# Joining the expert layer to the attention loops: one block, three normalisation units and a routing in two halves

## The chip, the cores and the metric

The kernel runs on one core of one Trainium2 chip. Its time is the device time of one execution in microseconds (us), and the median of several runs is given. The profile shows one execution; times in it count from its first instruction. TensorE does the matmuls, VectorE and ScalarE the work on rows, GpSimd further work on rows, and SyncE (SP) issues the transfers.

## The reference

Four sequences of 256 rows of width 256 pass through two layers. Layer 0 is a cross attention and a quantised feed-forward. Layer 1 has a self and cross attention (16 query heads, 4 key heads) and, in what the reference calls the feed-forward of layer 1, a second attention with 16 heads of 128, followed by a mixture of four experts. Its end is what the change touches:

```
h = layernorm(h) * ln2_w + ln2_b                     # 1024 rows of 256
raw  = softmax(h @ w_gate)                           # 4 experts
comb = softmax over the two largest of raw, else 0
hmid = gelu(h @ we1[e] + be1[e])                     # 256 -> 256, each expert
eout = hmid @ we2[e] + be2[e]
out  = residual + sum_e comb[:, e] * eout[e]
```

All four experts are computed for all rows, and `comb` weighs them. Results are float32.

## The kernel before

The rows are held as eight tiles of 128. Matmuls of float32 accuracy are done as three float16 passes over a high and a low part, so nearly every operand is cut in two: ScalarE writes the high part, another engine subtracts it from the full value to get the low part.

The program is a list of parts. Each part is one block, in which each engine has its own written order of instructions, with semaphore waits between engines; at a part's end the semaphores are cleared and all engines meet at a barrier. `layer1_attentions` holds two loops of 16 groups, each group four heads of one sequence; `layer1_moe` is a part of its own behind it.

In the second loop, `f_slots(n, first, last)` writes down one group's four slots on each engine. A head's chain runs over the engines: `f_score` (TensorE), `f_row_max` (VectorE), `f_exponent` (ScalarE), `f_row_inv` (VectorE), `f_prob_norm` (ScalarE), `f_prob_turn` (TensorE), `f_prob_copy` (ScalarE), `f_attend` (TensorE), `f_out_hi` (ScalarE), `f_out_lo` (VectorE), `f_out_project` (TensorE). Slot `j` holds the row maximum of head `j + 1` and the `f_out_lo` of head `j`. The last group, N - 1, has no projections of a next group in it. Behind a group, `f_group_out` (ScalarE) takes its sum out of PSUM and `f_residual` (GpSimd) adds it to `h`.

`layer1_moe` first normalises all eight tiles on all engines: statistics, the root on GpSimd, `ln_apply`, 16 transposes (`ln_turn`), the high part on ScalarE and the low part on VectorE, in two groups of four tiles. Then the gate's 48 small matmuls write 32 logits a row, `route` takes 17 steps on VectorE with two exponentials of ScalarE between them, and a table load changes ScalarE from Exp to Gelu. The experts are eight units `u`: half of the rows `u // 4`, expert `u % 4`. Each has `expert_up` (12 matmuls of 512 columns), `hidden` (two gelus and a copy on ScalarE), the low part on GpSimd, `expert_down` (24 matmuls of 256 columns, one PSUM bank for each of four tiles), and on VectorE the bias rows (`x += comb * bias`) and the sums (`x += comb * PSUM`). Four units of `expert_up` run ahead of `expert_down`. A tile of `expert_down` waits until the sum of the unit before has emptied its bank.

Of the kernel before, what the change touches and what calls it, by code (L numbers as in the profile page):

```python
# [21 lines left out]
P = 128  # L22
# [751 lines left out]
def layer1_attentions(nc, m):  # L774
# [79 lines left out]

    def heads(n):
        return (n % G) * G

    with nc.Block() as block:

        @block.sync  # L860
        def _(sp):
# [36 lines left out]
            with nc.allow_non_contiguous_dma(reason="feature vectors, one number per partition"):  # L898
                for dst, k in ((m.fcols[:, 22:24], "ln2_w"), (m.fcols[:, 24:26], "ln2_b")):
# [4 lines left out]
                             m.io["L1_ffn_w_gate"].rearrange("(c p) e -> p c e", p=P)).then_inc(s_moe, 16)  # L904
            sp.wait_ge(s_moe, 64)

        @block.tensor
        def _(pe):
# [211 lines left out]

            def f_slots(n, first, last):
# [95 lines left out]
            f_out_project(N - 1, 3)  # L1217

        @block.scalar
        def _(act):  # L1220
# [71 lines left out]
            def out_hi(n, j):  # L1292
                k = 4 * n + j
                act.wait_ge(s["o"], k + 1)
                done(act, s["wo"], k - 1)
                nc.scalar.activation(m.oT[:, j % 2, 0], ps_o, ACT.Copy).then_inc(s["ohi"], 1)

# [84 lines left out]
            def f_slots(n, first, last):  # L1382
                for j in range(4):
# [8 lines left out]
                    f_out_hi(n, j)  # L1392
                    if j == 0 and not first:
# [76 lines left out]
            f_slots(N - 1, False, True)  # L1470
            f_group_out(N - 1)

        @block.vector
        def _(dve):
# [159 lines left out]
            def f_slots(n, first, last):  # L1634
                for j in range(4):
# [8 lines left out]
                    f_out_lo(n, j)  # L1644
                    if n == 1 and j % 2:
                        f_stats(3, j // 2)
                    if n == 2 and j == 1:
                        f_var(3)

# [111 lines left out]
            dve.wait_ge(f["x"], N - G + 1)  # L1761
            m.ln_row_stats(m.h, EARLY, f_stats_next)

        @block.gpsimd
        def _(pool):
# [26 lines left out]
            def split_piece(n, j):  # L1792
# [17 lines left out]
                nc.gpsimd.tensor_tensor(lo, full, hi, ALU.subtract).then_inc(s["wlo"], 1)  # L1810

# [62 lines left out]
            def f_slots(n, first, last):  # L1874
                for j in range(4):
# [15 lines left out]
                    if j == 3 and n >= G and n % G == 0:  # L1891
                        f_join_streams(n // G - 1)

# [71 lines left out]
            f_residual(N - 1)  # L1965


def layer1_moe(nc, m):


    x, xn, hT, sem, bank, psf = m.x, m.xn, m.hT, m.sem, m.bank, m.psf
    tiles = list(range(NT))
    ln = m.ln_sems("m1")
    ln_gain, ln_shift, up_bias = m.fcols[:, 22:24], m.fcols[:, 24:26], m.fcols[:, 26:34]
    w_up = m.w_xq_moe[:, :, 0:2048].rearrange("p a (e c i) -> p a e c i", e=E, c=C)
    w_down = m.w_xq_moe[:, :, 2048:4096].rearrange("p a (e c d) -> p a e c d", e=E, c=C)
    gate32 = m.fcols[:, 34:42]
    gate = m.scratch[:, 16:32].rearrange("p (a c e) -> p a c e", a=2, c=C)
    down_bias = m.scratch32[:, 16:1040].rearrange("p (e d) -> p e d", e=E)
    AHEAD = 4  # L1980
    hid = [m.scratch32[:, 1040 + 1024 * p:2064 + 1024 * p].rearrange("p (c n) -> p c n", c=C) for p in range(AHEAD)]
    hid_pair = [m.scratch[:, 10272 + 2048 * p:12320 + 2048 * p].rearrange("p (a c n) -> p a c n", a=2, c=C)
                for p in range(AHEAD)]
    r = m.scratch32[:, 9240:9240 + 6 * 32].rearrange("p (k t e) -> p k t e", k=6, t=NT)
    logit, raw, rank, tmp, comb = (r[:, i] for i in range(5))
    beats, ties = (m.scratch32[:, 9432 + 128 * i:9560 + 128 * i].rearrange("p (t i j) -> p t i j", t=NT, i=E)
                   for i in range(2))
    earlier = m.scratch32[:, 9688:9704].rearrange("p (i j) -> p i j", i=E)
    s_order = sem("m1_order")
    tmax, tsum = m.small[:, 0:8], m.small[:, 8:16]  # L1990
    s_bias, gate_hi, gate_lo, gated = (sem("m1_" + k) for k in ("bias", "gate_hi", "gate_lo", "gated"))
# [209 lines left out]
```

## Time and profile before

| | |
|---|---|
| median of 3 runs | 697.89 us (696.50 to 698.77) |
| the profiled execution | 696.67 us |
| its span, first to last instruction | 694.9 us |
| busy: TensorE, VectorE, ScalarE, GpSimd | 617.0, 614.7, 547.2, 506.9 us |
| mean granted TensorE clock | 0.960 of full speed |

A row of the timeline gives the start, the duration, the engine, the line and the operation, what it writes from what it reads, its shape and how many instructions are merged; in brackets stands how long the engine had been idle and who ended that. A row of a view by line gives the count, the busy time and the mean duration in nanoseconds. A row of windows gives the length, the busy time and instructions of PE, PEld, DVE, ACT and POOL, the granted clock, the share of the DMA engines and GB/s.

### The profile page before, as it was taken

How to read it: one execution, taken by the hardware profiler on the slowest of the kernel's cores; microseconds unless marked ns; L12 is line 12 of the kernel's file. 1: busy time of each engine (PE TensorE's matmuls, PEld its weight loads, DVE VectorE, ACT ScalarE, POOL GpSimd, SP SyncE). 2: the span in 40 equal slices, each digit the busy share in tenths (PEclk: the TensorE clock that was granted, in tenths of full speed). 3: DMA queues.
4: the chain of work that ended last, by engine and by line, in shares of the span. 5: the costliest groups of instructions: out<-in, count | busy, mean ns of one | idle time of the engine just before them, and what ended most of it. 6: DMA issues, size and time to landing. Idle time of an engine off the chain costs nothing. (4 is left out here: it accounts for less than half of the span.)

```text
span 694.9 us, 18780 instructions
## 1 busy us (share of the span) xinstructions
PE 617.0 (89%) x6069; PEld 543.8 (78%) x6069; DVE 614.7 (88%) x1916; ACT 547.2 (79%) x1500; POOL 506.9 (73%) x613
## 2 busy tenths in 40 slices
PE   2545689999999999999889999999999999985996
PEld 1343589999999999988678888999999999973465
DVE  4988889999999999998879999999999999975587
ACT  5970598888888888889877889888888888883741
POOL 3573767777777777898766888888888888883441
PEclk9755999999999999999999999999999999998999
DMA  8501201111111111111100000000000000001001
GB/s 307 176 21 38 18 17 32 32 35 36 35 32 32 33 33 32 33 33 31 32 25 9 9 10 9 9 10 9 9 9 11 8 9 9 9 10 32 1 26 36
DMA packets 36480, 22.55 MB, mean 32 GB/s; under 512 B 10912, under 2 KB 34592, under 8 KB 36128
## 3 DMA queue, kind: packets, MB, share of 16 engines
q1 hardware_dynamic: 36384, 21.35, 10.7%
q8 instruction: 50, 0.82, 0.5%
q14 instruction: 46, 0.38, 0.2%
HBM read 20.29 MB, written 1.05 MB: 31 GB/s over the span
## 5 line engine op out<-in xcount | busy, mean ns | idle before, releaser
L1603 DVE SCALAR_TENSOR_TENSOR rope_b<-ps,small,const 64x256 f32<-64x256 f32 x256 | 123.7, 483 | 8.2
L1832 POOL TENSOR_TENSOR rope_a<-rope_a,rope_b 128x512 f32<-128x512 f32 x64 | 81.3, 1271 | 30.9 <-DVE rope_b L1603 30.2
L1052 PE MATMUL ps<-hT,w_fqkv 128*128 128x256 f16 x768 | 94.3, 273 | 0.0
L1839 POOL TENSOR_TENSOR qkT<-rope_a,qkT 128x512 f16<-128x512 f32 x64 | 74.2, 1159 | 10.9 <-ACT qkT L1337 9.9
L1052 PEld LDWEIGHTS ps<-hT,w_fqkv 128*128 128x128 f16 x768 | 75.1, 98 | 8.0
L1355 ACT ACTIVATE prob<-prob,inv_sum 128x128 f32<-128x128 f32 (+1 forms) x128 | 51.3, 448 | 34.5 <-DVE inv_sum L1625 34.5
L1008 PE MATMUL ps<-probT,vpair 128*128 128x128 f16 (+1 forms) x768 | 63.5, 232 | 4.7 <-DVE oT L1559 4.7
L1540 DVE CUSTOM_DVE_ANT_0 prob<-ps,mask,small 128x192 f32<-128x192 f32 (+1 forms) x128 | 56.6, 480 | 11.7 <-issue 11.2
L1265 ACT ACTIVATE prob<-prob,neg_max 128x192 f32<-128x192 f32 (+1 forms) x128 | 64.0, 501 | 3.5 <-DVE neg_max L1540 3.4
L1790 POOL TENSOR_TENSOR rope_b<-rope_b,qk_raw 128x512 f32<-128x512 f32 x32 | 40.6, 1269 | 34.5 <-DVE qk_raw L1515 34.4
L1008 PEld LDWEIGHTS ps<-probT,vpair 128*128 128x128 f16 x768 | 55.7, 98 | 9.4 <-issue 6.1
L1274 ACT ACTIVATE prob<-prob,inv_sum 128x192 f32<-128x192 f32 (+1 forms) x128 | 57.9, 500 | 5.0 <-DVE inv_sum L1548 4.4
L1346 ACT ACTIVATE prob<-prob,neg_max 128x128 f32<-128x128 f32 (+1 forms) x128 | 57.1, 450 | 5.2 <-DVE neg_max L1616 5.0
L1599 DVE SCALAR_TENSOR_TENSOR rope_a<-ps,small,const 128x256 f32<-128x256 f32 x128 | 60.7, 474 | 0.0
L1100 PE MATMUL ps<-probT,vpair 128*128 128x256 f32 (+1 forms) x256 | 53.8, 333 | 3.9 <-ACT probT L1364 3.8
L1281 ACT ACTIVATE probT<-ps 128x512 f16<-128x512 f32 x64 | 38.2, 597 | 23.7 <-PE ps L994 22.1
L981 PE MATMUL ps<-kT,qkT 128*128 128x192 f16 (+1 forms) x576 | 52.9, 237 | 1.6 <-DVE qkT L1528 1.6
L1115 PE MATMUL ps<-w_fo,oT 128*128 128x256 f16 x384 | 52.4, 273 | 0.4 <-DVE oT L1630 0.4
L1023 PE MATMUL ps<-w_xo,oT 128*128 128x256 f16 x384 | 52.4, 273 | 0.0
L1067 PE MATMUL ps<-w_fqkv,hT 128*128 128x256 f16 x384 | 52.1, 273 | 0.0
L949 PE MATMUL ps<-w_xq_moe,hT 128*128 128x256 f16 x384 | 51.9, 273 | 0.1
L1100 PEld LDWEIGHTS ps<-probT,vpair 128*128 128x128 f32 x256 | 43.5, 190 | 10.5 <-ACT probT L1364 5.9
(243 smaller groups left out, 1818.7 us busy)
## 6 DMA issues: line engine op xcount, KB each, us to landing
w_fo<-in_L_xattn_wq SPq DMA_DIRECT2D x2, 1024.0 KB, 10.1
w_fo<-in_L_xattn_wo SPq DMA_DIRECT2D x2, 1024.0 KB, 5.5
piece<-in_L_ffn_wq SPq DMA_DIRECT2D x16, 128.0 KB, 2.2
piece<-in_L_ffn_wk SPq DMA_DIRECT2D x16, 128.0 KB, 2.2
piece<-in_L_ffn_wv SPq DMA_DIRECT2D x16, 128.0 KB, 2.2
piece<-in_L_ffn_wo SPq DMA_DIRECT2D x16, 128.0 KB, 2.0
piece<-in_L_ffn_we SPq DMA_DIRECT2D x32, 64.0 KB, 1.9
x<-in_x SPq DMA_DIRECT2D x2, 512.0 KB, 6.6
```

The source lines that it names most:

```text
L981: last = nc.tensor.matmul(bank(2, at, at + w_), m.qkT[:, j // 2, a, q0:q0 + P], m.kT[:, n % 2, w, k0:k0 + w_], start=(i == 0), stop=(i == ...
L1008: last = nc.tensor.matmul(ps_o[:, o0:o0 + w_], m.vpair[:, n % 2, a, t], m.probT[:, j % 2, w, p0:p0 + w_], start=(t == 2 and i == 0), stop= ...
L1052: last = nc.tensor.matmul(bank(j % 2, 256 * i, 256 * i + 256), m.w_fqkv[:, w, c, i, bass.ds(h * HD, HD)], hT[:, a, c, bass.ds(b * S, S)], ...
L1100: last = nc.tensor.matmul(bank(7, o0, o0 + w_), vbuf[j // 2][:, t, j % 2], probT[:, j % 2, p0:p0 + w_], start=(t == 0), stop=(t == 1), ski ...
L1265: nc.scalar.activation(m.prob[:, j % 2, a0:a1], m.prob[:, j % 2, a0:a1], ACT.Exp, bias=m.neg_max[:, j % 2, t:t + 1], scale=-1.0, accum_out ...
L1274: nc.scalar.activation(m.prob[:, j % 2, a0:a1], m.prob[:, j % 2, a0:a1], ACT.Copy, scale=m.inv_sum[:, j % 2, t:t + 1]).then_inc(s["norm"], 1)
L1346: nc.scalar.activation(m.prob[:, j % 2, a0:a1], m.prob[:, j % 2, a0:a1], ACT.Exp, scale=-1.0, bias=m.neg_max[:, j % 2, t:t + 1], accum_out ...
L1540: nc.vector.tensor_tensor_reduce(m.prob[:, j % 2, a0:a1], bank(2, a0, a1), m.mask[:, a0:a1], rq[:, j, t:t + 1], 3e38, ALU.add, ALU.min, m. ...
L1599: nc.vector.scalar_tensor_tensor(out=rope_a[:, j % 2, cols], in0=bank(j % 2)[:, cols], scalar=f_bias[:, i, h:h + 1], in1=cosT, op0=ALU.add ...
L1603: nc.vector.scalar_tensor_tensor(out=rope_b[to, j % 2, cols], in0=bank(j % 2)[of, cols], scalar=f_bias[of, i, h:h + 1], in1=sinT[of], op0= ...
L1832: nc.gpsimd.tensor_tensor(rope_a[:, j % 2], rope_a[:, j % 2], rope_b[:, j % 2], ALU.add).then_inc(f["rope"], 1)
L1839: nc.gpsimd.tensor_tensor(m.qkT[:, j % 2, 1], rope_a[:, j % 2], m.qkT[:, j % 2, 0], ALU.subtract).then_inc(f["qlo"], 1)
```

## The change

The two parts become one, `layer1_loops_and_experts`, and the barrier between them goes. The normalisation is cut into three units: tiles 0 to 3 (complete once the second sequence's groups are done), tiles 4 and 5, and tiles 6 and 7, which need the last group. What it does on each engine:

- the statistics, the roots, the rows and the transposes of unit 0, the statistics of unit 1 and the cast of the gate are written into the slots of the last group;
- the low parts of the normalised rows move from VectorE to GpSimd (`g_lo`), and ScalarE writes every full value (`g_hi` with `full`);
- the routing is done for one half of the rows at a time, 17 steps each. The second half's gate stands on TensorE behind `expert_down(1)`, its routing on VectorE behind the sums of expert 1, and its two exponentials on ScalarE behind `hidden(4)`, between two further table loads;
- unit 2 is turned by TensorE behind `expert_up(3)`, and `expert_down(0)` waits until its high parts and full values are out of PSUM, since they lie in a bank that `expert_down` writes;
- the bias rows of some units are written ahead of the sums of earlier ones.

The core of the diff, engine by engine:

```diff
+    units = ((0, 1, 2, 3), (4, 5), (6, 7))
+    unit_psum = [[bank(2), bank(6)], [bank(6, 0, 256), bank(6, 256, 512)], [bank(7, 0, 256), bank(7, 256, 512)]]
```

SyncE, behind the loads of the loops:

```diff
+            sp.wait_ge(f["qk"], 4 * N)
+            sp.wait_ge(f["v"], 2 * N)
+            sp.dma_start(down_bias, m.io["L1_ffn_be2"].rearrange("e d -> (e d)").partition_broadcast(P).rearrange(
+                "p (e d) -> p e d", e=E)).then_inc(g["bias"], 16)
+            for T in tiles:
+                sp.wait_ge(g["added"], summed_rows(T // 4 * E + E - 1, T % 4))
+                sp.dma_start(m.out.rearrange("b (t p) d -> p (b t) d", p=P)[:, T], x[:, T]).then_inc(g["stored"], 16)
```

TensorE, the gate of one half, in `f_slots`, and behind the last group:

```diff
+            def gate_logits(half):
+                pe.wait_ge(g["gate_lo"], 1)
+                pe.wait_ge(g["lo"], 2 * half + 2)
+                for t in range(4):
+                    T = 4 * half + t
+                    for c in range(C):
+                        for i, (a, w) in enumerate(PASSES):
+                            last = nc.tensor.matmul(bank(4, E * t, E * t + E), hT[:, a, c, P * T:P * T + P], gate[:, w, c],
+                                                    start=(c == 0 and i == 0), stop=(c == C - 1 and i == 2))
+                last.then_inc(g["gated"], 1)
...
                     f_prob_turn(n, j)
+                    if last and j == 2:
+                        pe.wait_ge(f["hi"], 4 * B)
+                        pe.wait_ge(f["vcopy"], 2 * N)
+                        g_turn(0)
...
             f_out_project(N - 1, 3)
+            pe.wait_ge(g["hi"], 4)
+            g_turn(1)
...
+            gate_logits(0)
...
+            expert_up(0)
...
+            expert_up(1)
+            expert_up(2)
+            expert_up(3)
...
+            g_turn(2)
+            pe.wait_ge(g["route"], 2)
+            pe.wait_ge(g["hi"], 12)
...
+            expert_down(0)
+            expert_down(1)
+            pe.wait_ge(g["added"], summed_rows(1, 0))
+            gate_logits(1)
+            expert_up(4)
+            expert_up(5)
+            expert_down(2)
+            expert_up(6)
+            expert_down(3)
+            expert_up(7)
+            for u in range(E, 2 * E):
+                expert_down(u)
```

ScalarE:

```diff
+                    if last and j == 3:
+                        g_hi(0, 1, False)
                     f_out_hi(n, j)
+                    if last and j == 2:
...
+                        nc.scalar.activation(gate[:, 0].rearrange("p c e -> p (c e)"), gate32, ACT.Copy,
+                                             scale=WS).then_inc(g["gate_hi"], 1)
+                        g_hi(0, 0, False)
+                        g_hi(0, 0, True)
...
+            g_hi(0, 1, True)
             f_group_out(N - 1)
+            for c in range(C):
+                g_hi(1, c, False)
+                g_hi(1, c, True)
+            route_exps(0, 0)
+            route_exps(0, 1)
+            nc.scalar.preload_act_table(ACT.Gelu)
+            for u in range(AHEAD):
+                hidden(u)
+            for c in range(C):
+                g_hi(2, c, False)
+                g_hi(2, c, True)
+            hidden(4)
+            nc.scalar.preload_act_table(ACT.Exp)
+            route_exps(1, 0)
+            route_exps(1, 1)
+            nc.scalar.preload_act_table(ACT.Gelu)
+            for u in range(5, 2 * E):
+                hidden(u)
```

VectorE:

```diff
                     f_out_lo(n, j)
+                    if last and j == 0:
+                        g_stats(0)
+                        g_var(0)
+                    if last and j == 1:
+                        g_rows(0)
+                        g_stats(1)
+                    if last and j == 2:
+                        g_var(1)
+                        dve.wait_ge(g["gate_hi"], 1)
+                        nc.vector.scalar_tensor_tensor(out=gate[:, 1].rearrange("p c e -> p (c e)"), in0=gate32, scalar=WS,
+                                                       in1=gate[:, 0].rearrange("p c e -> p (c e)"), op0=ALU.mult,
+                                                       op1=ALU.subtract).then_inc(g["gate_lo"], 1)
...
-            dve.wait_ge(f["x"], N - G + 1)
-            m.ln_row_stats(m.h, EARLY, f_stats_next)
+            g_rows(1)
+            route(0)
+            g_rows(2)
+            dve.wait_ge(g["ready"], 1)
+            dve.wait_ge(g["bias"], 16)
+            bias_rows(0)
+            bias_rows(1)
+            expert_rows(0)
+            bias_rows(2)
+            expert_rows(1)
+            route(1)
+            bias_rows(3)
+            bias_rows(4)
+            expert_rows(2)
+            bias_rows(5)
+            expert_rows(3)
+            bias_rows(6)
+            expert_rows(4)
+            bias_rows(7)
+            expert_rows(5)
+            expert_rows(6)
+            expert_rows(7)
```

GpSimd:

```diff
+                    if last and j == 1:
+                        g_root(0)
+                    if last and j == 2:
...
+                        g_root(1)
+                    if last and j == 3:
+                        g_lo(0, 0)
+                        g_lo(0, 1)
...
             f_residual(N - 1)
+            g_lo(1)
+            pool.wait_ge(f["x"], N + 1)
+            nc.gpsimd.tensor_tensor(x[:, NT - 2:NT], x[:, NT - 2:NT], h_[:, NT - 2:NT], ALU.add).then_inc(g["ready"], 1)
+            g_root(2)
+            hidden_lo(0)
+            hidden_lo(1)
+            g_lo(2)
+            for u in range(2, 2 * E):
+                hidden_lo(u)
```

`g_stats`, `g_var`, `g_root`, `g_rows`, `g_turn`, `g_hi` and `g_lo` are the steps of the normalisation for one unit; `route(0)` has the statistics and the variance of unit 2 between its steps 2 and 3 and behind its step 7. `hidden`, `hidden_lo`, `expert_up` and `expert_down` are those of the old part.

## Rows read from the trace of the kernel before

**Rows 1.** Windows of the expert stretch: length, busy PE, PEld, DVE, ACT, POOL, clock, DMA.
```profile
652.40:684.60 32.20, 31.41 (x217) 21.05 (x218) 23.96 (x46) 17.36 (x22) 17.25 (x8) 1.00 0.05 17
```

**Rows 2.** Timeline of the last attention group, VectorE and ScalarE.
```profile
622.24 0.48 DVE L1630 SCALAR_TENSOR_TENSOR oT<-ps,fcols,oT 128x256 f16<-128x256 f32 x1 [1.23 <-ACT oT L1373]
...
622.65 0.28 DVE L1616 CUSTOM_DVE_ANT_0 prob<-ps,const 128x128 f32<-128x128 f32 x1
...
629.62 0.49 ACT L1364 ACTIVATE probT<-ps 128x384 f32<-128x384 f32 x1 [0.28 <-PE ps L1091]
...
631.63 0.48 DVE L1630 SCALAR_TENSOR_TENSOR oT<-ps,fcols,oT 128x256 f16<-128x256 f32 x1 [1.77 <-ACT oT L1373]
...
632.03 2.05 DVE L174 BATCH_NORM_STATS2 stats<-h 128x6 f32<-128x256 f32 x6
```

**Rows 3.** Timeline of the expert part, start to first `expert_down`, all engines.
```profile
636.44 0.62 DVE L185 BATCH_NORM_AGGREGATE meanvar<-stats 128x2 f32<-128x6 f32 x4 [2.36 <-PEq L312]
...
638.39 2.68 DVE L202 TENSOR_SCALAR xn<-h,meanvar,rstd 128x256 f32<-128x256 f32 x8
...
638.87 3.55 PE L211 MATMUL ps<-const,xn 128*128 128x128 f32 x16 [5.87 <-DVE xn L202]
...
640.88 1.45 ACT L225 ACTIVATE hT<-ps,fcols 128x512 f16<-128x512 f32 x2 [4.25 <-PE ps L211]
...
644.05 0.74 PE L2074 MATMUL ps<-w_fqkv,hT 128*128 128x4 f16 x24 [1.63 <-DVE hT L246]
...
647.23 0.19 DVE L2136 TENSOR_REDUCE small<-ps 128x8 f32<-128x32 f32 x1 [1.15 <-PE ps L2074]
...
649.76 1.28 ACT L2109 ACT_TABLE_LOAD   x1
...
651.05 1.26 ACT L2098 ACTIVATE w_fqkv<-ps,fcols 128x512 f32<-128x512 f32 x2
...
652.26 1.67 DVE L2171 SCALAR_TENSOR_TENSOR x<-w_fqkv,x 128x256 f32<-128x256 f32 x4
...
653.31 1.25 ACT L2098 ACTIVATE w_fqkv<-ps,fcols 128x512 f32<-128x512 f32 x2
...
657.57 2.78 PE L2059 MATMUL ps<-w_xq_moe,w_fqkv 128*128 128x256 f16 x24
```

**Rows 4.** View by line and form, 618 to 695, ScalarE and GpSimd.
```profile
L2098 ACT ACTIVATE w_fqkv<-ps,fcols 128x512 f32<-128x512 f32 x16 | 10.5, 681 | 10.4 <-POOL w_fqkv L2030 6.6 <-PE ps L2043 3.8
...
L2103 ACT ACTIVATE w_fqkv<-w_fqkv 128x1024 f16<-128x1024 f32 x8 | 8.5, 1057 | 0.3
...
L2030 POOL TENSOR_TENSOR w_fqkv<-w_fqkv 128x1024 f16<-128x1024 f32 x8 | 17.2, 2164 | 16.4 <-ACT w_fqkv L2103 16.2
```

**Rows 5.** Timeline, VectorE beside GpSimd: in the experts, and before the loops.
```profile
670.04 2.13 POOL L2030 TENSOR_TENSOR w_fqkv<-w_fqkv 128x1024 f16<-128x1024 f32 x1 [3.08 <-ACT w_fqkv L2103]
...
671.21 1.24 DVE L2171 SCALAR_TENSOR_TENSOR x<-w_fqkv,x 128x256 f32<-128x256 f32 x1
...
72.65 1.18 POOL L1941 TENSOR_TENSOR mask<-mask,const 128x128 f32<-128x128 f32 x2
...
72.98 1.40 DVE L1727 SCALAR_TENSOR_TENSOR tab_sin<-rope_a,const 128x128 f32<-128x128 f32 x4
...
74.31 0.48 DVE L1727 SCALAR_TENSOR_TENSOR rope_a<-rope_a,const 128x128 f32<-128x128 f32 x2
```

**Rows 6.** Windows of half a microsecond; behind the five busy times stands the granted clock.
```profile
635.00:635.50 0.50, 0.00 (x0) 0.00 (x0) 0.00 (x0) 0.00 (x0) 0.00 (x0) 0.83 0.00 0
...
642.00:642.50 0.50, 0.42 (x3) 0.14 (x1) 0.50 (x1) 0.50 (x2) 0.00 (x0) 0.84 0.00 0
```

**Rows 7.** Chain that ended last: start, duration, engine, tile, line, instructions.
```profile
657.73 2.62 PE ps L2059 x24
...
660.35 2.59 PE ps L2043 x12
...
691.14 0.79 DVE x L2178 x2
```

More of the change, by code:

```diff
@@ new lines, in layer1_loops_and_experts @@
+    unit_full = [[raw_halves[:, 0], raw_halves[:, 1]], [m.qk_raw[:, 0, 0], m.qk_raw[:, 0, 1]],
+                 [m.qk_raw[:, 1, 0], m.qk_raw[:, 1, 1]]]
+    g = {k: sem("m1_" + k) for k in (
+        "stats", "var", "eps", "root", "rows", "turned", "hi", "lo", "bias", "gate_hi", "gate_lo", "gated", "route", "exp",
+        "ready", "order", "up", "gelu", "hid_hi", "hid_lo", "down", "added", "stored")}
+    up_bias, gate32 = m.fcols[:, 26:34], m.fcols[:, 34:42]
+    gain2, shift2 = m.fcols[:, 22:24], m.fcols[:, 24:26]
@@ new lines, in expert_up @@
+            def expert_up(u):
+                half, e = u // E, u % E
+                pe.wait_ge(g["lo"], 2 * half + 2)
+                if u >= 2:
+                    pe.wait_ge(g["gelu"], 2 * (u - 1))
+                for ic in range(2):
+                    for c in range(C):
+                        for i, (a, w) in enumerate(PASSES):
+                            last = nc.tensor.matmul(bank(2 * (u % 2) + ic), w_up[:, a, e, c, ic * P:(ic + 1) * P],
+                                                    hT[:, w, c, 512 * half:512 * half + 512],
+                                                    start=(c == 0 and i == 0), stop=(c == C - 1 and i == 2))
+                    last.then_inc(g["up"], 1)
@@ new lines, in latest, with bias_rows @@
+            def latest(half, before):
+                return max([n for (_kind, u), n in rank_of.items() if u // E == half and n < before], default=-1)
+            def bias_rows(u):
+                half, e = u // E, u % E
+                for t in range(4):
+                    T = 4 * half + t
+                    at = latest(half, rank_of["bias", u])
+                    if at >= 0:
+                        dve.wait_ge(g["added"], at + t + 1)
+                    nc.vector.scalar_tensor_tensor(out=x[:, T], in0=down_bias[:, e], scalar=comb[:, T, e:e + 1],
+                                                   in1=x[:, T], op0=ALU.mult, op1=ALU.add).then_inc(g["added"], 1)
@@ new lines, in expert_rows @@
+            def expert_rows(u):
+                half, e = u // E, u % E
+                for t in range(4):
+                    T = 4 * half + t
+                    dve.wait_ge(g["down"], 4 * u + t + 1)
+                    dve.wait_ge(g["added"], latest(half, rank_of["sum", u]) + t + 1)
+                    nc.vector.scalar_tensor_tensor(out=x[:, T], in0=bank(4 + t, 0, 256), scalar=logit[:, T, e:e + 1],
+                                                   in1=x[:, T], op0=ALU.mult, op1=ALU.add).then_inc(g["added"], 1)
@@ L2183 @@
-PARTS = (layer0_attention, layer0_ffn, layer1_attentions, layer1_moe)
+            g_lo(1)
[7 more added lines that the diff above has]
+                hidden_lo(u)
+PARTS = (layer0_attention, layer0_ffn, layer1_loops_and_experts)
 def kernel(**inputs):
```

354 lines of the change are left out of this document (172 added, 182 removed).

## The prediction

> **What bounds the kernel now.** I read three views in this order: the stages by window, the timeline of the last attention group and the expert part, and the chain that ended last. In the windows the reader is to see that from 652.4 to 684.6 TensorE is busy 31.41 of 32.2 us [rows 1]: there the experts run at TensorE's pace. What can be won lies ahead of that, and what can be lost is any hole cut into it. The timeline shows where the front ends: the last group's `f_out_lo` starts at 631.63 [rows 2], the first gelu at 651.05 and the first `expert_down` at 657.57 [rows 3]. From there the chain is one row after another of 12 matmuls in 2.59 (`expert_up`) or 24 in 2.62 (`expert_down`), and the last sum ends at 691.14 + 0.79 = 691.93 [rows 7]. So: 631.63 → 651.05 (19.4) → 657.57 (6.5) → 691.93 (34.4). I work out the same marks for the changed kernel. Behind the last sum lie 2.97 us to the span's end (694.9) and 1.77 more to the execution's 696.67; both stay. The runs' median, 697.89, is 1.2 above this execution.
>
> **The last group gets longer.** VectorE works in the order written. `f_row_max` of the next head stands directly behind `f_out_lo` (622.24 + 0.48, next at 622.65 [rows 2]), and the same happens one head later: in this group each head's chain passes through that point, so what is put there lies on the path although VectorE idles elsewhere.
> - Head 0: four statistics (six took 2.05, so 0.34 each) and four aggregations with the epsilon (0.62 and about 0.2): 1.4 + 0.85 = **+2.25** [rows 2, 3].
> - Head 1: four `g_rows` tiles (eight took 2.68) and two statistics: 1.35 + 0.7 = **+2.05** [rows 2, 3].
> - Head 2, ScalarE: the gate's cast and two 128x512 activations (two took 1.45), 1.7 together, ahead of `f_prob_copy`, which today waits 0.28: **+1.45** [rows 2, 3].
> - Eight transposes on TensorE and the third activation fall into waits that the two terms above open, and cost nothing; without that cover they would add about 1.5 and 0.7 [rows 3].
>
> The last `f_out_lo` so starts at 631.63 + 5.75 = 637.4.
>
> **From there to the first gelu.** The barrier between the blocks and the whole normalisation ahead of the first expert are gone. What remains: `g_rows(1)`, two tiles, 0.7; four transposes (sixteen took 3.55 at half clock; I take 0.7); the gate's 24 matmuls, 0.74; four `g_hi` activations of half the width (between 1.45 and 2.9 by the full width's 0.73 each, I take 1.7, the pace of a pipelined half); routing steps of 0.2 each with two short exponentials; a table load of 1.28 [rows 3]. In order: TensorE ends `f_out_project` at 638.75, turns until 639.45, gates until 640.2; ScalarE is through `g_hi(1)` at 641.2 and the first exponential at 641.5; five steps and the second exponential end at 643.0; behind the load the first gelu starts at 644.3.
>
> That leaves the collisions between GpSimd and VectorE. A bias row of 128x256 takes 0.42 alone (four in 1.67 [rows 3]). The one that starts at 671.21 lasts 1.24: GpSimd's subtraction runs from 670.04 to 672.17, and the bias row ends 0.28 behind it [rows 5]. The table products at 72.98 show the same inside a stream: four took 1.40 beside GpSimd's two mask sums, two later ones 0.48 [rows 5]; so GpSimd gets in between two operations of a stream. Where a two-input operation meets a GpSimd one I let it wait. The second `g_rows(1)` tile then waits for `g_lo(0, 1)`, and two routing products wait for `g_lo(1)` and for the sum that makes `ready` (each about half of the 2.16 of a 128x1024 subtraction, an estimate [rows 4]): 2.3 in all. The first gelu starts at **646.6**, 4.4 earlier than today (bounds 644.3 and 647.2).
>
> **To the first `expert_down`.** New is the wait of TensorE for `hi` 12, which is `g_hi(2)`. On ScalarE it is queued behind `hidden(0)` to `hidden(3)`: four times two gelus and a copy (starts at 651.05 and 653.31 today, 2.25 a piece [rows 3], 9.1 in all), then four activations, 1.7. TensorE has done expert_up 0 to 3 long before. So 646.6 + 10.85 = **657.45**, where it was 657.57: the front's whole gain is gone here, and TensorE has idled some 3.7 us.
>
> **The second half's routing in the middle.** Marks from that `expert_down(0)` on:
> - `gate_logits(1)` overwrites bank 4, so it waits for the first tile of `expert_rows(1)`, behind `bias_rows(2)`. GpSimd has `g_lo(2)` and two subtractions queued up by the same wait, 1.16 + 2 x 2.15 = 5.45; then four bias rows and one sum: **7.65** (5.4 without collision). Gate 0.75 and `expert_up(4)` 2.6: it ends at 11.0.
> - Behind `expert_up(4)`: the last gelu 0.65, its copy 1.1, the Exp table 1.3, the exponential 0.3, five steps 1.1, a port wait of 0.15, ten more steps 2.4: **7.0** [rows 3, 4]. VectorE stands in `route(1)` all that time, and behind it are queued `bias_rows(3)` and `(4)`, eight operations, 3.3, and then `expert_rows(2)`, which frees the banks of `expert_down(3)`. `hidden_lo(5)` and `hidden_lo(6)` are ready 8.5 and 10.9 behind `expert_up(4)`, both before the eight are done, and take 2.15 each: 7.0 + 3.3 + 4.3 = **14.6** (10.3 without). TensorE has only `expert_up(5)`, `expert_down(2)` and `expert_up(6)`, 7.8, to fill it.
> - Then the first sum 0.5, five `expert_down` and one `expert_up`, 15.65, a wait of 0.8 for `bias_rows(7)` behind `hidden_lo(7)`, and the last sums 0.7: **17.7** (16.9 without) [rows 7].
>
> Together 11.0 + 14.6 + 17.7 = 43.3 against 34.4 today; without a collision 8.8 + 10.3 + 16.9 = 36.0. The `down_bias` load moves ahead of the group's end, long before `bias_rows(0)` needs it; it and the eight stores lie beside this work, and SP has nothing else queued.
>
> The granted clock: today it drops inside 635.0 to 635.5, less than 4 us behind the group's last `f_out_lo`, and is back inside 642.0 to 642.5, 3.3 us after TensorE started again at 638.87 [rows 2, 3, 6]. The 7 us hole ahead of `expert_down(3)` should do the same: 3.3 us at half rate lose **1.6**. The hole ahead of `expert_down(0)` too, but there the 7.65 is VectorE's and hides it.
>
> The Trainium skill (ScalarE: Activation LUTs, What ACT_TABLE_LOAD costs) speaks against this change: each switch of set costs a load of 1.28 and a drain of 1.38. In this trace the load stands at 649.76 and the gelu starts 0.01 after its end [rows 3], so I see no drain; by the page the one added load on the path would make the sum 1.4 more.
>
> **The sum.** 646.6 + 10.85 + 43.3 + 1.6 = 702.35 for the last sum, against 691.93: +10.4. On the execution's 696.67 that is 707.1; on the median it would be 708.3. I forecast **707**.
>
> **The rivals.**
> 1. *The collisions cost nothing* (chance 0.12, the other side). Should VectorE hold the port through a stream of bias rows, so that GpSimd waits, all terms in brackets hold: first gelu 644.3, + 10.85 + 36.0 = 691.15, or 0.8 below today, and 697 with the median; with the clock's 1.6, 698.7. It decides from where the collisions cost less than 2 us in all. For it: VectorE idles in between, and the stream is back to back. Against: rows 5. The Trainium skill (SBUF — State Buffer, Who interferes with whom) has whoever issues first hold the pair for one whole instruction; by that rule, GpSimd gets its turn between two, and rows 5 agree.
> 2. *Half of them cost* (0.25). If only the eight bias rows escape, or only one of the two subtractions lands, the sum loses 2 to 5 us: 702 to 705.
> 3. *The additions in the last group hide* (0.05). If ScalarE or TensorE, not VectorE, set the head's pace, 4.3 us come off: 702.7. Rows 2 speak against it, since `f_row_max` follows `f_out_lo` at once.
> 4. *More holes* (0.08): a clock that falls at `expert_down(0)` too and isn't hidden: +1.6, 709.
>
> The forecast itself holds 0.5. With a third of rival 1 going below 695.8 by small errors of mine, faster by over 0.3% (about 2 us, what a measurement of this kernel can tell from no change) has 0.04, within it 0.10, slower 0.86. The range, 700 to 711, leaves out most of rival 1 below, and 4 us of errors above.
>
> **What would show it.** In the changed trace: the last group's `f_row_max` 2.2 and 4.3 us late; the first gelu about 4 us earlier than today; the first `expert_down` within 1 us of 657.5, with TensorE idle ahead of it on ScalarE's `g_hi(2)`; a hole of 5 to 7 us ahead of `expert_down(3)`, ended by VectorE; bias rows of over 1 us beside GpSimd; two more table loads of 1.28; 43 us from the first `expert_down` to the last sum. It is wrong if that stretch is near 36, which means that the collisions are off the path, or if the first gelu comes before 644, which means that the last group didn't stretch.

## The result, and the profile after

The changed kernel takes 706.95 us (median of 4 runs, 706.11 to 708.08) against 698.11 for the kernel before beside it: a ratio of 1.0131, 95% interval 1.0107 to 1.0155, so 8.8 us slower. The profiled executions are 707.57 and 696.67. Of the 10.9 us between these two, 9.8 lie in the stretches of the table; 0.7 lie ahead of them and 0.4 behind the last sum (5.16 instead of 4.74). The prediction held the end constant, and why it grew is not shown.

The same marks as in the prediction, each stretch from one mark to the next, in us:

| stretch | before | forecast | after |
|---|---|---|---|
| last group, its first `f_out_lo` to its last | 9.39 | 15.1 | 14.62 |
| to the first gelu | 19.42 | 9.2 | 8.81 |
| to the first `expert_down` | 6.52 | 10.85 | 11.00 |
| to the last sum's end | 34.36 | 44.9 | 45.05 |
| sum | 69.69 | 80.1 | 79.48 |

The timeline of the changed kernel, VectorE and ScalarE, from the last group to the first gelu (to be set beside [rows 2, 3]):

```profile
622.93 0.48 DVE L1828 SCALAR_TENSOR_TENSOR oT<-ps,fcols,oT 128x256 f16<-128x256 f32 x1 [1.23 <-ACT oT L1542]
623.33 1.40 DVE L1864 BATCH_NORM_STATS2 stats<-h 128x6 f32<-128x256 f32 x4
...
625.36 0.28 DVE L1814 CUSTOM_DVE_ANT_0 prob<-ps,const 128x128 f32<-128x128 f32 x1
...
628.84 1.37 DVE L1881 TENSOR_SCALAR xn<-h,meanvar,rstd 128x256 f32<-128x256 f32 x4
...
637.55 0.48 DVE L1828 SCALAR_TENSOR_TENSOR oT<-ps,fcols,oT 128x256 f16<-128x256 f32 x1 [2.51 <-ACT oT L1542]
637.95 1.62 DVE L1881 TENSOR_SCALAR xn<-h,meanvar,rstd 128x256 f32<-128x256 f32 x2
...
643.82 0.98 DVE L1910 TENSOR_TENSOR w_fqkv<-w_fqkv,small 128x16 f32<-128x16 f32 x1
...
645.07 1.28 ACT L1657 ACT_TABLE_LOAD   x1
646.36 1.26 ACT L1460 ACTIVATE w_fqkv<-ps,fcols 128x512 f32<-128x512 f32 x2
```

`f_row_max` (line 1814), which stood 0.41 behind the start of `f_out_lo`, now stands 2.43 behind it, with the statistics in between. The group has grown by 5.2. Behind it the work to the first gelu is more than halved, so the gelu comes 4.7 earlier than before.

The timeline of the experts (to be set beside [rows 3, 5, 7]); where rows of two engines overlap in time they are to be read side by side:

```profile
656.70 0.57 ACT L1441 ACTIVATE qk_raw<-ps,fcols 128x256 f32<-128x256 f32 x1
...
657.36 8.26 PE L1218 MATMUL ps<-w_xq_moe,w_fqkv 128*128 128x256 f16 x48 [3.81 <-issue]
...
658.45 4.20 POOL L2159 TENSOR_TENSOR w_fqkv<-w_fqkv 128x1024 f16<-128x1024 f32 x2
...
661.40 0.48 DVE L1951 SCALAR_TENSOR_TENSOR x<-ps,w_fqkv,x 128x256 f32<-128x256 f32 x1 [0.80 <-PE ps L1218]
...
663.08 1.66 DVE L1941 SCALAR_TENSOR_TENSOR x<-w_fqkv,x 128x256 f32<-128x256 f32 x4
...
665.46 0.74 PE L1185 MATMUL ps<-w_fqkv,hT 128*128 128x4 f16 x24
...
675.63 6.99 DVE L1941 SCALAR_TENSOR_TENSOR x<-w_fqkv,x 128x256 f32<-128x256 f32 x8
...
677.26 4.69 POOL L2159 TENSOR_TENSOR w_fqkv<-w_fqkv 128x1024 f16<-128x1024 f32 x2 [4.43 <-ACT w_fqkv L1465]
...
682.55 1.65 DVE L1951 SCALAR_TENSOR_TENSOR x<-ps,w_fqkv,x 128x256 f32<-128x256 f32 x4
...
683.17 4.71 PE L1218 MATMUL ps<-w_xq_moe,w_fqkv 128*128 128x256 f16 x24 [6.56 <-DVE x L1951]
...
701.93 0.48 DVE L1951 SCALAR_TENSOR_TENSOR x<-ps,w_fqkv,x 128x256 f32<-128x256 f32 x1 [0.17 <-PE ps L1218]
```

Two holes are cut into TensorE's row: 3.81 ahead of `expert_down(0)`, which ends when ScalarE's last `g_hi(2)` does, and 6.56 ahead of `expert_down(3)`, which ends with VectorE's sum of expert 2. Behind both holes the matmuls run at half the clock: the sums of `expert_down(0)` come 1.28 apart (0.48 and a wait of 0.80), and `expert_down(3)` takes 4.71 where the same row takes 2.78 at full clock [rows 3]. The windows show the granted clock as the last number but two:

```profile
646.36:657.36 11.00, 5.78 (x28) 2.81 (x29) 8.61 (x16) 10.77 (x16) 4.54 (x3) 0.96 0.00 0
657.36:665.46 8.10, 8.10 (x49) 6.04 (x50) 4.23 (x11) 0.00 (x0) 5.29 (x3) 0.64 0.01 2
...
668.80:682.55 13.75, 7.81 (x49) 4.49 (x46) 9.78 (x24) 9.27 (x12) 6.81 (x3) 0.92 0.00 0
...
663.00:663.50 0.50, 0.50 (x6) 0.36 (x5) 0.50 (x3) 0.00 (x0) 0.00 (x0) 0.75 0.00 0
...
687.00:687.50 0.50, 0.50 (x6) 0.41 (x5) 0.30 (x1) 0.00 (x0) 0.00 (x0) 0.86 0.77 256
```

In the front of the experts ScalarE is busy 10.77 of 11.00 us, and TensorE 5.78. Where TensorE was busy 31.41 of 32.2 us before [rows 1], it is busy 7.81 of 13.75 in the stretch that the second routing was written into. The clock is back at full inside 663.0 to 663.5 and 687.0 to 687.5, 5.9 and 4.0 us after TensorE's restart.

### The profile page after: what moved, and what is told of

Read it like the earlier page. It is cut to its first block, busy times and chain, and to the rows that moved or that the text cites. A ratio compares the mean times of both kernels' runs of the same rounds, so it can differ in the third digit from the quotient of the medians.

```text
span 705.8 us, 18806 instructions
## 1 busy us (share of the span) xinstructions
PE 622.0 (88%) x6069; PEld 546.4 (77%) x6069; DVE 619.1 (88%) x1928; ACT 552.2 (78%) x1510; POOL 512.1 (73%) x618
## 4 chain that ended last, share of the span: by engine, by line
DVE 48%; issue 16%; PE 14%; ACT 8%; POOL 3%; DVEq 1%; ACTq 0%; POOLq 0%
DVE rope_b L1801 11%; DVE rope_a L1797 5%; ACT prob L1401 4%; DVE prob L1738 3%; DVE rope_b L1712 3%; PE ps L1218 3%; DVE qk_raw L1713 3%; DVE prob L1814 3%; PE ps L1098 2%; DVE oT L1828 2%; DVE xn L1691 2%; PE ps L1146 2%; PE ps L1198 1%; DVE probT L1751 1%; DVE oT L1757 1%
## 5 line engine op out<-in xcount | busy, mean ns | idle before, releaser
L2189 POOL TENSOR_TENSOR qkT<-rope_a,qkT 128x512 f16<-128x512 f32 x64 | 74.2, 1159 | 10.9 <-ACT qkT L1506 9.6
```

Of the source, the lines that this page charges most:

```text
L2189: nc.gpsimd.tensor_tensor(m.qkT[:, j % 2, 1], rope_a[:, j % 2], m.qkT[:, j % 2, 0], ALU.subtract).then_inc(f["qlo"], 1)
```

## The experiments

My theory: the loss is three things one behind the other, the place of the added work in the last group, ScalarE's queue ahead of the first `expert_down`, and VectorE's bias rows queued ahead of sums that TensorE waits for, made long by GpSimd. The rivals: VectorE's total work sets the time in any order; collisions cost nothing; the half clock alone makes the loss.

The profiles start the last group at up to 2.3 us different times, so each profile is read from the last group's first `f_out_lo` to the last sum's end; the medians and ratios are those of the timed runs. A profile shows one execution: that of the changed kernel lies 0.6 us above its median, that of F 1.6 and those of B and I 1.4 below, that of G 1.3 and that of H 2.1 above. Where the two gains differ, both are given.

| kernel | last group | first gelu | first down | last sum | sum | median, ratio to before |
|---|---|---|---|---|---|---|
| before | 9.39 | 19.42 | 6.52 | 34.36 | 69.69 | |
| changed | 14.62 | 8.81 | 11.00 | 45.05 | 79.48 | 706.95, 1.0131 |
| A sums first | 14.50 | 8.81 | 11.00 | 42.50 | 76.81 | 705.32, 1.0103 (1.0088 to 1.0118) |
| B unit 2 early | 14.41 | 8.81 | 7.02 | 46.00 | 76.24 | 705.79, 1.0109 (1.0094 to 1.0124) |
| C = A + B | 14.63 | 8.81 | 7.02 | 43.33 | 73.79 | 701.86, 1.0054 (1.0039 to 1.0069) |
| D clock kept | 14.26 | 8.80 | 10.96 | 44.00 | 78.02 | 706.53, 1.0113 (1.0086 to 1.0140) |
| E one operand in PSUM | 14.33 | 8.81 | 11.00 | 39.77 | 73.91 | 702.70, 1.0056 (1.0035 to 1.0076) |
| F holes of the last group | 11.94 | 8.06 | 11.00 | 44.98 | 75.98 | 704.39, 1.0080 (1.0057 to 1.0102) |
| G = C + F | 11.21 | 8.03 | 7.02 | 44.52 | 70.78 | 698.55, 1.0001 (0.9983 to 1.0019) |
| H = B + F, first bias on TensorE | 11.89 | 8.30 | 7.02 | 42.76 | 69.97 | 696.84, 0.9965 (0.9947 to 0.9983) |
| I = H, sums ahead of bias | 11.97 | 8.08 | 7.02 | 37.58 | 64.65 | 693.36, 0.9923 (0.9909 to 0.9937) |
| J = I, all bias on TensorE | 11.98 | 8.04 | 7.03 | 39.59 | 66.64 | 695.06, 0.9962 (0.9948 to 0.9975) |

### A. The sums ahead of the bias rows

```diff
 def route(half):
...
                 if half == 0:
                     g_stats(2)
+                else:
+                    bias_rows(3)
...
             route(1)
-            bias_rows(3)
-            bias_rows(4)
             expert_rows(2)
+            bias_rows(4)
             bias_rows(5)
```

> The change with another order on VectorE in the second half's routing: `bias_rows(3)` stands inside `route(1)`, where VectorE waits 5.6 us for ScalarE's exponential, and `expert_rows(2)` follows directly behind `route(1)`, ahead of `bias_rows(4)` and `bias_rows(5)`. Theory (the eight bias rows queued ahead of `expert_rows(2)` are what keeps `expert_down(3)` waiting 6.6 us, and the half clock behind that wait is its consequence): `expert_rows(2)` begins at about 675.6 instead of 682.6, TensorE has no hole ahead of `expert_down(3)`, that group runs in 2.6 us instead of 4.7; but bias rows 4 and 5 then stand ahead of the third sums, so that a wait of about 3 us comes back one group later and `expert_down(4)` begins near 684.7 instead of 690.3. Net 5 to 6.5 us less than the changed kernel, about 701. Rival (VectorE's and GpSimd's rows together set the second half, in whatever order they stand): 0 to 2 us less.

Timeline, VectorE, GpSimd and TensorE:

```profile
675.15 1.66 DVE L1953 SCALAR_TENSOR_TENSOR x<-ps,w_fqkv,x 128x256 f32<-128x256 f32 x4
676.73 8.89 DVE L1943 SCALAR_TENSOR_TENSOR x<-w_fqkv,x 128x256 f32<-128x256 f32 x8
676.78 4.68 POOL L2160 TENSOR_TENSOR w_fqkv<-w_fqkv 128x1024 f16<-128x1024 f32 x2 [4.44 <-PE ps L1218]
...
683.23 2.12 POOL L2160 TENSOR_TENSOR w_fqkv<-w_fqkv 128x1024 f16<-128x1024 f32 x1 [1.76 <-ACT w_fqkv L1465]
...
686.17 13.56 PE L1218 MATMUL ps<-w_xq_moe,w_fqkv 128*128 128x256 f16 x96 [4.83 <-DVE x L1953]
```

The hole ahead of `expert_down(3)` is gone, as expected. But bias rows 4 and 5, now next in line, take 8.89 rather than 3.3, since all three of GpSimd's remaining `hidden_lo` fall beside them, and TensorE waits 4.83 one unit later, with half the clock behind it. Of 5 to 6.5 us 2.7 came in the profile and 1.6 in the median. The hole was where the theory had put it, but its size was wrong, and by the median the gain also fits the rival's 0 to 2 us; A alone does not decide between them.

### B and C. Unit 2 ahead of the third gelu, and both edits

```diff
             expert_up(2)
-            expert_up(3)
...
             g_turn(2)
+            expert_up(3)
...
-            for u in range(AHEAD):
-                hidden(u)
+            hidden(0)
+            hidden(1)
             for c in range(C):
                 g_hi(2, c, False)
                 g_hi(2, c, True)
+            hidden(2)
+            hidden(3)
```

> The change with the last two tiles' normalisation taken ahead of the gelus: `g_turn(2)` stands before `expert_up(3)` on TensorE, and ScalarE's four `g_hi(2)` between `hidden(1)` and `hidden(2)` instead of behind `hidden(3)`. Theory (the first `expert_down` waits 3.8 us for ScalarE's queue alone, and it then runs at half clock because of that pause): `expert_down(0)` begins at about 653.6 instead of 657.4, right behind `expert_up(3)`, at full clock in 2.6 us instead of 5.3; the sums of it then wait for the eight bias rows, which end at 655.2, and `bias_rows(2)` meets GpSimd's `hidden_lo(2)` and pays about 1.5 for it; `gate_logits(1)` at 660 to 661 instead of 665.5, and everything behind it earlier by the same. 4.5 to 5.5 us less than the changed kernel. Rival (the sums' rows and their collisions are next in line, so that the earlier start only lengthens the wait behind it): 1 to 3 us less. If the half clock were due to the pattern of `expert_down` and not to the pause, the group would still take 5.3 us and the gain be under 3.

> Both edits together: `bias_rows(3)` inside `route(1)` with the sums of expert 2 directly behind it, and `g_hi(2)` ahead of `hidden(2)`. Theory: the two waits are independent of one another, so the gains add: 9 to 12 us less than the changed kernel, 695 to 698, on a level with the kernel before, with the 5.8 us of the last attention group still paid. Rival (one shared limit behind both, VectorE's rows): no more than the larger of the two alone.

Timeline of B:

```profile
648.07 9.79 DVE L1943 SCALAR_TENSOR_TENSOR x<-w_fqkv,x 128x256 f32<-128x256 f32 x8
...
653.18 1.34 POOL L2149 TENSOR_TENSOR hT<-qk_raw,hT 128x512 f16<-128x512 f32 x1
653.28 2.78 PE L1218 MATMUL ps<-w_xq_moe,w_fqkv 128*128 128x256 f16 x24
655.14 4.70 POOL L2161 TENSOR_TENSOR w_fqkv<-w_fqkv 128x1024 f16<-128x1024 f32 x2 [0.63 <-ACT w_fqkv L1465]
...
657.78 1.65 DVE L1953 SCALAR_TENSOR_TENSOR x<-ps,w_fqkv,x 128x256 f32<-128x256 f32 x4
...
658.40 2.78 PE L1218 MATMUL ps<-w_xq_moe,w_fqkv 128*128 128x256 f16 x24 [2.33 <-DVE x L1953]
```

`expert_down(0)` starts at 653.28 and is done at full clock, so its 3.8 were ScalarE's queue and its half clock came from the pause. But GpSimd's `g_lo(2)` and `hidden_lo(2)` moved up too, and the eight bias rows ahead of the first sums grew from 7.00 to 9.79: `expert_down(1)` waits 2.33. 3.2 us came in the profile and 1.2 in the median, where 4.5 to 5.5 were expected: this is what the rival had said, a longer wait behind the earlier start. Both edits together give 5.7 and 5.1, about half of the size expected. In the profile the two gains add (2.7 + 3.2); by the medians the two together give more than the sum (1.6 + 1.2), so the rival (no more than the larger of the two alone) is excluded.

### D. The clock kept up

16 and 24 matmuls that nobody reads ahead of `expert_down(0)` and `expert_down(3)`:

```diff
             pe.wait_ge(g["route"], 2)
+            spin(4, 0, 16)
...
             expert_up(6)
+            pe.wait_ge(g["gelu"], 12)
+            spin(3, 5, 24)
             expert_down(3)
```

> The change with matmuls that nobody reads put into TensorE's two waits: 16 of 512 columns ahead of the wait of `expert_down(0)` and 24 ahead of `expert_down(3)`, into PSUM banks that are free there. Nothing else moves; the waits end when they did. Theory (the pause lowers the clock, and the half clock alone makes `expert_down(0)` and `expert_down(3)` take 5.3 and 4.7 us where 2.6 is the length at full clock): both take 2.6; `gate_logits(1)` 2.6 earlier, and about 1.7 of the second group's 2.1 reach the end: 4 to 4.7 us less than the changed kernel. Rival (these groups are slow for another reason, as rows that are written while they are read): both keep their length, time unchanged, or up to 1 us longer where the added matmuls end late.

Timeline, and one window:

```profile
657.47 5.41 PE L1223 MATMUL ps<-w_xq_moe,w_fqkv 128*128 128x256 f16 x48 [0.32 <-ACT qk_raw L1449]
658.60 4.21 POOL L2167 TENSOR_TENSOR w_fqkv<-w_fqkv 128x1024 f16<-128x1024 f32 x2
660.70 3.58 DVE L1949 SCALAR_TENSOR_TENSOR x<-w_fqkv,x 128x256 f32<-128x256 f32 x4
...
664.73 0.75 PE L1185 MATMUL ps<-w_fqkv,hT 128*128 128x4 f16 x24 [1.85 <-DVE x L1959]
665.35 7.03 PE L1198 MATMUL ps<-hT,w_xq_moe 128*128 128x512 f16 x24
```

```profile
666.00:668.00 2.00, 2.00 (x6) 0.73 (x5) 0.14 (x1) 0.00 (x0) 0.00 (x0) 0.50 0.00 0
```

Both groups ran at full clock, so the pause was the cause of their length. Yet the gain is 1.5 in the profile and 0.4 in the median, which the intervals of the two ratios do not tell from none, where 4 to 4.7 were expected: with sums that come early, `bias_rows(2)` stands beside GpSimd and takes 3.58, not 1.66, and the gate's matmuls start 7.26 behind `expert_down(0)`, not 8.10. Then the clock fell anyway, inside `expert_up(4)` and `(5)`, which took 7.03 for 5.34. The half clock and the collision stand in for one another; that the clock alone makes the loss is refuted, since with 1.5 gained and 1.7 still lost to the clock (7.03 against 5.34) 6.6 of the 9.8 us remain.

### E. One operand of eight bias rows out of SBUF

```diff
+                    first = down_bias[:, e]
+                    if u in (3, 4):
+                        dve.wait_ge(g["down"], 4 * 2 + t + 1)
+                        first = bank(4 + t, 0, 256)
-                    nc.vector.scalar_tensor_tensor(out=x[:, T], in0=down_bias[:, e], scalar=comb[:, T, e:e + 1],
+                    nc.vector.scalar_tensor_tensor(out=x[:, T], in0=first, scalar=comb[:, T, e:e + 1],
```

> The change with the first operand of `bias_rows(3)` and `bias_rows(4)` taken from PSUM (the result of the third `expert_down`, which lies there) instead of from SBUF; the bias of these two units is left out and a product of other values added in its place. Same instructions, sizes and order, one SBUF operand fewer. Theory (the rows take 6.99 for eight instead of 3.3 because both of their inputs lie in SBUF while GpSimd's `hidden_lo` reads SBUF too): the eight take 3.3 to 3.6, `expert_rows(2)` begins about 3.5 earlier, the wait ahead of `expert_down(3)` falls from 6.6 to about 3; 3 to 4.5 us less than the changed kernel. Rival (the eight are slow for their own number or for their waits on the rows before them, not for GpSimd): 6.5 to 7 again, time unchanged.

The kernel leaves out the bias of these two units. First the changed kernel's slow rows seen singly, then the experiment's eight (timeline, GpSimd and VectorE):

```profile
677.26 2.43 POOL L2159 TENSOR_TENSOR w_fqkv<-w_fqkv 128x1024 f16<-128x1024 f32 x1 [4.43 <-ACT w_fqkv L1465]
677.62 2.35 DVE L1941 SCALAR_TENSOR_TENSOR x<-w_fqkv,x 128x256 f32<-128x256 f32 x1
...
679.89 2.33 DVE L1941 SCALAR_TENSOR_TENSOR x<-w_fqkv,x 128x256 f32<-128x256 f32 x1
```

```profile
675.00 3.23 DVE L1945 SCALAR_TENSOR_TENSOR x<-ps,w_fqkv,x 128x256 f32<-128x256 f32 x8
676.63 4.36 POOL L2163 TENSOR_TENSOR w_fqkv<-w_fqkv 128x1024 f16<-128x1024 f32 x2 [4.44 <-ACT w_fqkv L1465]
678.14 1.65 DVE L1955 SCALAR_TENSOR_TENSOR x<-ps,w_fqkv,x 128x256 f32<-128x256 f32 x4
678.76 4.05 PE L1218 MATMUL ps<-w_xq_moe,w_fqkv 128*128 128x256 f16 x24 [2.79 <-POOL w_fqkv L2163]
```

In the changed kernel two of the eight rows last 2.35 and 2.33 and the others 0.48: each of the two starts just behind the start of a `hidden_lo` and ends 0.27 to 0.28 behind its end. With one operand in PSUM the same eight take 3.23, the last half of them beside `hidden_lo`. From the first of the eight to the sums it is 3.14 instead of 6.92, the hole is 2.79, and 5.6 us come off in the profile, 4.3 in the median (3 to 4.5 were expected); about 1.1 of the 5.6 lies ahead of the routing, where the clock came back sooner in this execution. (The row names GpSimd as what ended the hole; a releaser is inferred, and the first sum, which frees the bank, ends at 678.62, 0.14 ahead of the matmul.) Collisions are real and on the path; the rival that they cost nothing is refuted.

### F and G. The last group's waits, and the three edits together

```diff
+                    if last and j == 1:
+                        g_stats(0, (3,))
+                        g_var(0)
+                    if last and j == 2:
+                        g_rows(0)
                     if not (last and j == 3):
                         f_row_inv(n + (j + 1) // 4, (j + 1) % 4)
...
-                    f_out_lo(n, j)
                     if last and j == 0:
-                        g_stats(0)
-                        g_var(0)
+                        g_stats(0, (0, 1, 2))
                     if last and j == 1:
-                        g_rows(0)
                         g_stats(1)
                     if last and j == 2:
                         g_var(1)
+                    f_out_lo(n, j)
```

with `g_turn(0)` behind `f_attend` and `f_out_project`, and three of the four `g_hi(0)` behind `f_prob_copy(3)`.

> The change with the same normalisation work in the last attention group, but put where its engines wait anyhow: three statistics ahead of `f_out_lo(0)`, the fourth and the variance ahead of `f_row_inv(2)`, the statistics of the next two tiles ahead of `f_out_lo(1)`, `g_rows(0)` ahead of `f_row_inv(3)`; `g_turn(0)` behind the attention matmuls of that step, and three of ScalarE's four `g_hi(0)` behind `f_prob_copy(3)`. Theory (the 5.2 to 5.9 us by which the last group grew are the place of the added work in each queue, not its amount): the last `f_out_lo` near 632.5 instead of 637.6, first gelu near 641.5, and as everything behind it is one chain, 4 to 5 us less than the changed kernel. Rival (the group is limited by the sum of its work on VectorE, or the gain is spent on the next wait behind it): 0 to 2 us less.

> Three edits in one: the normalisation in the waits of the last group, `g_hi(2)` ahead of `hidden(2)`, and `bias_rows(3)` inside `route(1)` with the sums of expert 2 directly behind it. Theory (the three losses of the change stand one behind the other and add): the two later edits gave 5 us, the first one 4 to 5 more: 696.5 to 698.5, on a level with the kernel before or 1 us below it, although the rows of bias and the sums are still more than 10 us longer behind the first expert_down than before. Rival (a gain ahead of the gelus is spent in the wait for the bias rows): 700 to 702.

Timeline of F:

```profile
621.61 0.48 DVE L1828 SCALAR_TENSOR_TENSOR oT<-ps,fcols,oT 128x256 f16<-128x256 f32 x1 [0.26 <-ACT oT L1542]
...
626.52 2.37 DVE L1885 TENSOR_SCALAR xn<-h,meanvar,rstd 128x256 f32<-128x256 f32 x4
...
633.55 0.48 DVE L1828 SCALAR_TENSOR_TENSOR oT<-ps,fcols,oT 128x256 f16<-128x256 f32 x1 [2.80 <-ACT oT L1542]
```

The same work in other places of the same queues: the group takes 11.94 instead of 14.62, and the gain reaches the end (3.5 in the profile, 2.6 in the median; 4 to 5 were expected). The other half of the 5.2 stays: the four `g_rows` now meet GpSimd's residual and take 2.37, not 1.37, and stand ahead of `f_row_inv(3)`. With the two later edits the kernel is level with the one before (698.55 against 698.84). So three placements account for nearly the whole loss, 8.7 of 9.8 us in the profile and all of it in the median. VectorE has the same instructions in G as in the changed kernel, so the rival that its total work sets the time in any order is refuted.

### H, I, J. The bias on TensorE

```diff
+                    if u < E:
...
+                        for a in range(2):
+                            nc.tensor.matmul(down_bank(u, t), mean_row, bias_pair[:, a, e], start=(a == 0), stop=False)
...
             expert_rows(2)
-            bias_rows(4)
             expert_rows(3)
+            bias_rows(4)
             bias_rows(5)
-            bias_rows(6)
             expert_rows(4)
-            bias_rows(7)
+            bias_rows(6)
             expert_rows(5)
+            bias_rows(7)
```

The first hunk is H (with B's and F's edits, and the first half's bias rows gone from VectorE), the second is what I does to it, and J has `u < 2 * E` and no bias row at all.

> As the one with three edits, but `bias_rows` of the first half is done away with: the output bias of each expert, scaled and split into two fp16 parts, is added by two more matmuls per tile (128x256, a constant stationary tile) in `expert_down(0)` to `expert_down(3)`, so that VectorE has sums alone in the middle, and bias rows only for the second half, behind the routing. The split costs one ScalarE and one VectorE instruction of 128x1024. Theory (what is left of the change's loss is bias rows that stand ahead of sums while GpSimd works in SBUF): no hole is left between the first and the last expert_down but short ones; first expert_down near 649, 4 units of 3.5 us, 4 groups of 2.6 for expert_up, 4 of 2.6 for the second half, 0.7 for the gate: last sum 36 to 39 us after it, 686 to 688, so 690 to 693 us in all, below the kernel before. Rival (the chain of the second routing, or ScalarE's gelus and GpSimd's `hidden_lo` of about 2.2 each, takes the place of the rows): 694 to 697.

> As the one with the first half's bias on TensorE, but VectorE's order in the second half is sums of expert 3, then bias rows 4 and 5, sums 4, bias 6, sums 5, bias 7, sums 6 and 7 (before: bias 4 stood ahead of the sums of expert 3, met GpSimd's two `hidden_lo` and took 5.42 instead of 1.66, and TensorE waited 3.6 us for it, ahead of the fifth expert_down, with half the clock behind the wait). Theory (each bias row queued ahead of a sum that is due costs TensorE a wait and then clock): the fifth expert_down begins right behind `expert_up(7)`, at about 676 instead of 682.2, and the last four groups then take 2.62 each at full clock: last sum at 687 to 688.5 instead of 693.6, 5 to 6.5 us less than that kernel, 691 to 692. Rival (VectorE's 3.3 us of bias and sums for each unit against TensorE's 2.62 then set the tail, and the bias rows meet GpSimd's last `hidden_lo`): 1 to 3 us less, 694 to 696.

> As the one before, but the bias of the second half is on TensorE too, so that VectorE has no bias row at all: 8 more matmuls of 128x256 in each of the last four expert_down, 0.87 us each by what they took in the first half. Theory (with the sums ahead, TensorE alone sets the tail): 4 x 0.87 = 3.5 us longer from the fifth expert_down to the end, so 2.5 to 3.5 us more than the kernel beside it. Rival (VectorE's bias rows still set the tail there): the same time or less than the kernel beside it.

Timeline of H:

```profile
669.59 5.42 DVE L1957 SCALAR_TENSOR_TENSOR x<-w_fqkv,x 128x256 f32<-128x256 f32 x4
669.64 4.69 POOL L2175 TENSOR_TENSOR w_fqkv<-w_fqkv 128x1024 f16<-128x1024 f32 x2 [4.44 <-ACT w_fqkv L1473]
...
682.15 10.94 PE L1226 MATMUL ps<-w_xq_moe,w_fqkv 128*128 128x256 f16 x72 [3.59 <-DVE x L1968]
```

and of I:

```profile
667.97 4.37 POOL L2175 TENSOR_TENSOR w_fqkv<-w_fqkv 128x1024 f16<-128x1024 f32 x2 [4.44 <-ACT w_fqkv L1473]
...
672.12 3.27 DVE L1957 SCALAR_TENSOR_TENSOR x<-w_fqkv,x 128x256 f32<-128x256 f32 x8
...
674.11 5.40 PE L1226 MATMUL ps<-w_xq_moe,w_fqkv 128*128 128x256 f16 x48
680.30 2.78 PE L1226 MATMUL ps<-w_xq_moe,w_fqkv 128*128 128x256 f16 x24 [0.79 <-DVE x L1968]
```

H missed its forecast (690 to 693) by 4 us: one unit of bias rows left ahead of the sums of expert 3 met both `hidden_lo` (5.42 for 1.66) and opened the hole again. I moves that unit and those of experts 6 and 7 behind the sums: there is no hole ahead of the fifth `expert_down`, and eight bias rows take 3.27, since GpSimd is nearly through when they start (667.97 + 4.37 against 672.12). I takes 3.5 us less than H by the medians, 2.9 by the ratios and 5.3 in the profile (5 to 6.5 were expected), and 0.9923 of the kernel before (1.4 us above the forecast's upper end). It is the fastest of all. J is 1.7 us slower than I (2.0 in the profile; 2.5 to 3.5 were expected): in the tail, with the sums ahead, TensorE is the bound, and I's waits for bias rows, 0.79 and 0.37, are cheaper than the matmuls that replace them.

## Why the prediction was right, and where a step failed

- **The last group.** Forecast +5.75, measured +5.23. From one `f_out_lo` to the next the three steps grew by 1.87, 2.20 and 1.16, where 2.25, 2.05 and 1.45 were forecast. Not foreseen: the clock fell in this group too (granted clock 0.50 from 630.0 to 635.5; TensorE had been idle from 628.65 to 630.37), and the eight transposes took 1.94, where they take 1.06 in F at full clock. ScalarE's added work and TensorE's `f_prob_turn(3)` at half clock end within 0.02 us of each other (635.53 and 635.51), so the profile does not show which of the two set the third step.
- **To the first gelu.** Forecast 9.2, measured 8.81. The collisions charged there are seen: 1.62 for two `g_rows(1)`, 0.98 for a routing product whose like takes 0.17.
- **To the first expert_down.** Forecast 10.85, measured 11.00; B showed that ScalarE's queue is the cause.
- **From the first expert_down to the gate.** Forecast 7.65, measured 8.10. The size held, the step failed. The prediction had `bias_rows(2)` wait for GpSimd, and wrote of the clock's fall that "there the 7.65 is VectorE's and hides it". The reverse happened: the clock fell, the sums came 1.28 apart, and by the time VectorE reached `bias_rows(2)` GpSimd was through, so these rows took 1.66 with no collision. D, with the clock kept, brought the collision that the prediction had charged (3.58, and 7.26 to the gate). The slower of the two hides the other, and the prediction had picked the wrong one.
- **The routing and the eight bias rows.** From the end of `expert_up(4)` to the sums, forecast 14.6, measured 13.75; the eight rows forecast at 7.6, measured 6.99. E confirms the collision: 3.23 without it. By the Trainium skill (SBUF — State Buffer, Who interferes with whom) the port pair that VectorE and GpSimd share is an exclusive lock; the two rows of 2.35 and 2.33 and their release at the ends of `hidden_lo` agree with that. The same section has a VectorE instruction with at most one input in SBUF not contend, outside its two-port modes; E's 3.23 agrees. The `g_rows`, with one large input, do wait in F (2.37 for four, 1.37 alone); whether they run in one of the modes left out there, no run shows.
- **The hole and its clock.** A hole of 5 to 7 and 1.6 of clock were forecast; measured 6.56 and 1.9 (4.71 against 2.78). The clock's return took 4.0 and 5.9 us where the prediction had taken 3.3: mis-sized.
- **The table loads.** The page on ScalarE: Activation LUTs of the Trainium skill (What ACT_TABLE_LOAD costs), named in the prediction, has a drain of 1.38 for each switch. After, the load at 645.07 ends at 646.35 and the gelu starts at 646.36. The measurement decides: 1.28 is the whole price here.
- **The number.** The size was better than the steps. The prediction's own sum had 708.3 for the median; it forecast the 707.1 of the execution as 707, and the median came out at 706.95. Behind the first `expert_down` the errors are +0.45 to the gate, -0.85 in the routing and the rows, and +0.56 behind them, and they cancel to 0.15; that a clock at half rate cost about what the missing collision would have cost is luck.

The first rival (collisions cost nothing) fell with E, the third (the additions hide) with the group's 14.62, though F shows that half of them can be hidden by another place. Of the second (half of the collisions cost) one part came true: the collision of `bias_rows(2)` did not land, the two of the eight rows did. Of the fourth the condition came true (the clock fell at `expert_down(0)` and was not hidden), but its 1.6 did not come on top, since it stood in for that collision.

## What to carry to other kernels

An instruction costs by its place in its engine's queue: ask what is queued behind it and who waits for that, and put what nobody waits for (here bias rows) behind what someone does (sums). When an edit moves work earlier, the other engines' work moves with it; price the new neighbours, since a row of VectorE with both inputs in SBUF cost up to five times as much beside GpSimd here (2.35 against 0.48). Two costs that fall into the same stretch hide each other, so removing one shows the other: test them together.

## What was unexpected of the hardware

- The granted clock fell to half (1.2 of 2.4 GHz) behind short pauses, and not each time. In D it stood at half from 665.5, although TensorE had paused only from 662.88 to 664.73 and then run the gate's 24 matmuls of 4 columns. After the same pause of 2.33 ahead of `expert_down(1)` the group took 2.78 in B, at full clock, and 4.03 in C and 4.45 in G.
- One operand in PSUM freed VectorE's rows from GpSimd: 3.23 against 6.99 for eight rows of the same size. `g_rows`, with one large input, which lies in SBUF, still waits (2.37 for four, 1.37 alone).
